# Norms by tile in the prologue of an attention and expert block, and weights of the first experts by another queue

### Which function is being tuned?

```python
xn = _layernorm(x, axis=-1)
x = x + _L0_attn_ref(xn, W_attn, b_attn, W_proj, b_proj) + _L0_ffn_ref(xn, choice_w, w1, w2)

# attention: per head, causal softmax of q k / sqrt(8), times v, then a projection
att = softmax(where(causal, einsum('bhqd,bhkd->bhqk', q, k) * scale, -inf))
y = einsum('btc,dc->btd', einsum('bhqk,bhkd->bhqd', att, v), W_proj) + b_proj

# experts: each takes its 512 best tokens by router probability
probs = softmax(einsum('bsd,ed->bse', x, choice_w))
G, I = top_k(swapaxes(probs, -1, -2), k)          # x_in: the rows I of x
h = silu(einsum('bekd,edf->bekf', x_in, w1))
out = zeros_like(x).at[b_idx, I].add(G[..., None] * einsum('bekf,efd->bekd', h, w2))
```

### What does the change do?

- The norms are made tile by tile: each product puts the 16 heads' norms of one tile of 128 tokens onto its own 16 partitions of one bank, so that one maximum over the bank gives all tiles' maxima. Running maxima are then taken in one row on one partition, and the roots and shifts are made for all tiles in two pieces.
- The first chunk's shifts are copied straight from `shift` into `q_aug`, in 16 transfers. The rows of zeros and ones are copied in early, in place of a fill of all `k_aug`.
- The parts are stored in three pieces, (0, 512), (512, 1024), (1024, 2048). All stores stand before the staging of the second chunk.
- The first parts are cast from the bank on ScalarE; remainders are made on VectorE alone (before, GpSimd made some).
- The products with the value weights and the router's logits are moved apart from the queries and keys, and spread through the prologue. Fourteen products of the identity run on TensorE while the inputs load.
- The input's first chunk is loaded, then the weights, then its other chunks.
- The first four experts' weights are loaded by the sync queue, behind the staging of the first group. GpSimd gathers for experts 0 and 1 first, for expert 2 once the first expert's tokens are transposed, and then three ahead.

```diff
+            load_x(0)
             sp.dma_start(w_rows[:, 0:3, :], w_attn.rearrange("(i p) c -> p i c", p=P)).then_inc(s_w, 16)
...
+            for c in range(1, NC):
+                load_x(c)
...
+            store_parts(0)
             sp.wait_ge(s_xn, NC)
             sp.dma_start(xn_dram.rearrange("(n p) c -> p n c", p=P), xn[:, :, :]).then_inc(s_xnsent, 16)
...
+            store_parts(1)
+            sp.wait_ge(s_dram[0], 16 * N_PIECE_DMAS)
             stage_products(sp, 0, chunk(0), s_stage_q[0])
             stage_k(sp, 0, chunk(0), s_stage_k[0])
-            store_shifts(1, s_dram[1])
+            sp.wait_ge(s_shift, 1)
+            for h in range(HG):
+                for n in range(TPC):
+                    sp.dma_start(q_aug[HALF * (h % 2) + ROWS:HALF * (h % 2) + ROWS + 1, h // 2, P * n:P * (n + 1)],
+                                 shift[H * n + h:H * n + h + 1, 0, :]).then_inc(s_stage_q[0], 16)
+            for i in range(2):
+                sp.dma_start(shift_rows[:, 0, i * T // 2:(i + 1) * T // 2].rearrange("h (m t) -> m h t", t=P),
+                             shift[:, i, :]).then_inc(s_shiftsent, 16)
+            store_parts(2)
+            sp.wait_ge(s_shiftsent, 16 * (1 + 2))
             sp.wait_ge(s_flag, 1)
...
-            stage_shifts(sp, 0, chunk(0), s_stage_q[0])
-            store_parts(1, range(3), s_dram[1], (N, 2 * N))
-            sp.wait_ge(s_dram[1], 16 * (N_PIECE_DMAS[1] - 6))
+            sp.wait_ge(s_dram[1], 16 * N_PIECE_DMAS)
             stage_q(sp, 0, chunk(1), s_stage_q[1])
             stage_k(sp, 0, chunk(1), s_stage_k[1])
-            store_parts(1, range(3), s_dram[1], (2 * N, T))
-            sp.wait_ge(s_dram[1], 16 * N_PIECE_DMAS[1])
+            sp.wait_ge(s_dram[2], 16 * N_PIECE_DMAS)
             for c in range(2, NC):
                 stage_q(sp, 0, chunk(c), s_stage_q[c])
                 stage_k(sp, 0, chunk(c), s_stage_k[c])
             sp.dma_start(total_dram.rearrange("(n p) c -> p n c", p=P), x_sb[:, :, :]).then_inc(s_basesent, 16)
+            for e in range(XB):
+                sp.dma_start(w1_x[:, e, :], w1[e]).then_inc(s_wx[e], 16)
+                sp.dma_start(w2_x[:, e, :, :], w2[e].rearrange("(f p) c -> p f c", p=P)).then_inc(s_wx[e], 16)
...
             # GpSimd
-            pool.memset(k_aug[:, :, :], 1.0).then_inc(s_const, 1)
...
-                pool.dma_start(w1_x[:, i, :], w1[e]).then_inc(s_got[i], 16)
-                pool.dma_start(w2_x[:, i, :, :], w2[e].rearrange("(f p) c -> p f c", p=P)).then_inc(s_got[i], 16)
+                if e >= XB:
+                    pool.dma_start(w1_x[:, i, :], w1[e]).then_inc(s_got[i], 16)
+                    pool.dma_start(w2_x[:, i, :, :], w2[e].rearrange("(f p) c -> p f c", p=P)).then_inc(s_got[i], 16)
...
-            for e in range(XB):
-                fetch(e)
+            fetch(0)
+            fetch(1)
+            pool.wait_ge(s_xgT, 1)
+            fetch(2)
...
-                if e + XB < E:
-                    fetch(e + XB)
+                if e + 3 < E:
+                    fetch(e + 3)
...
             # ScalarE, at the end of its prologue
+            act.wait_ge(s_norm, 2 * NC)
+            act.wait_ge(s_keycol, 1)
+            for i in range(2):
+                act.activation(bound[:, i, :], flat(7)[:, (2 + i) * P:(3 + i) * P], ACT.Sqrt,
+                               scale=key_col[:, i:i + 1]).then_inc(s_mb, 1)
...
             # VectorE, in the middle of its prologue
+            dve.wait_ge(s_norm, 2 * NC)
+            dve.reduce_max(most[:, :, :], flat(7).rearrange("p (s i t) -> p s i t", s=2, i=2), AX.X)\
+               .then_inc(s_cols, 1)
+            remainder(3, 0)
+            remainder(3, 1)
+            dve.wait_ge(s_const, 3)
+            dve.wait_ge(s_rows, 1)
+            rows = flat(0)[0:1, :].rearrange("o (s n h) -> o s n h", s=2, h=H)
+            small_step(dve.tensor_copy(key_row[:, 0, PRE:, :], rows[:, 0, :, :]))
+            for i, w in enumerate((1, 2, 4, 8)):
+                last = dve.tensor_tensor(key_row[:, (i + 1) % 2, PRE:, :], key_row[:, i % 2, PRE:, :],
+                                         key_row[:, i % 2, PRE - w:PRE + NT - w, :], ALU.max)
...
+            dve.wait_ge(s_mb, 2)
+            dve.tensor_scalar(shift[:, :, :], bound[:, :, :], -1.02, None, ALU.mult).then_inc(s_shift, 1)
...
             # TensorE: the prologue's order after
+            for i in range(WARM):
+                pe.matmul(flat(6)[:, 0:P], ident[:, :], ident[:, :], start=True, stop=True)
...
+            queries_and_keys(0)
+            transpose_xn(2)
+            queries_and_keys(1)
+            transpose_xn(3)
+            pe.wait_ge(s_const, 3)
+            norms(0)
+            queries_and_keys(2)
+            norms(1)
+            queries_and_keys(3)
+            logits(0)
+            value_products(0)
+            norms(2)
+            logits(1)
+            value_products(1)
+            norms(3)
...
+            logits(2)
...
+            value_products(2)
+            logits(3)
+            value_products(3)
```

More of the change, by code:

```diff
@@ L180, in block_kernel @@
         row_shift = sb("row_shift", [P, NSH, HG * NT], BF16)
[L181 to L185, removed]
+        NB = P // H
+        head_sel = sb("head_sel", [P, 2 * P - H], BF16)
+        bound = sb("bound", [P, 2, P])
+        shift = sb("shift", [P, 2, P], BF16)
         m_space = sb("m_space", [P, T])
[L187 removed]
         causal = sb("causal", [P, P])
         probs = sb("probs", [P, PB, HG, N])
[L190 removed]
         sq = probs[:, 0, :, :].rearrange("p h n -> p (h n)").bitcast(BF16).rearrange("p (s t) -> p s t", s=2)
@@ L271, in block_kernel @@
         s_pool = sem("pool_step")
-        s_fmax = sem("bound_max_ready")
-        s_fall = sem("bound_max_shared")
+        s_cols = sem("column_maxima_ready")
+        s_rows = sem("maxima_rows_product")
+        s_keyrow = sem("key_maxima_row_ready")
+        s_keycol_ps = sem("key_maxima_spread")
+        s_keycol = sem("key_maxima_column_ready")
+        s_small = sem("vector_small_step")
+        s_ones = sem("key_shift_rows_set")
         s_flag = sem("bounds_judged")
@@ L298, in block_kernel @@
         s_sq = sem("squares_ready")
-        s_norm = [sem(f"{x}_norms_product") for x in ("key", "query")]
-        s_mm = sem("bound_squared_ready")
+        s_norm = sem("norms_product")
         s_mb = sem("bound_ready")
@@ L303, in block_kernel @@
         SIDES = ("k", "q")
-        s_cast = [[sem(f"{x}_part_cast{i}") for i in range(2)] for x in SIDES]
-        s_rem = [[sem(f"{x}_remainder{i}") for i in range(2)] for x in SIDES]
-        s_dram = [sem(f"parts_in_dram{i}") for i in range(2)]
+        s_cast = [[sem(f"{x}_part_cast{i}") for i in range(NC)] for x in SIDES]
+        s_rem = [[sem(f"{x}_remainder{i}") for i in range(NC)] for x in SIDES]
+        s_dram = [sem(f"parts_in_dram{i}") for i in range(NP)]
+        s_shiftsent = sem("shifts_in_dram")
         s_restage = sem("first_rows_restaged")
-        s_early = sem("parts_in_dram_for_maxima")
-        s_kmax = sem("key_norms_read")
-        s_cmax = sem("chunk_bound_max_ready")
         s_stage_q = [sem(f"q_staged{c}") for c in range(NC)]
@@ L335, in block_kernel @@
         s_got = [sem(f"expert_loaded{i}") for i in range(XB)]
+        s_wx = [sem(f"first_weights_loaded{i}") for i in range(XB)]
         s_xgT_ps = sem("gathered_transposed")
@@ L401, in _, with load_x @@
             x_t = x[0].rearrange("(n p) c -> p n c", p=P)
-            for c in range(NC):
+            def load_x(c):
                 sp.dma_start(x_sb[:, TPC * c:TPC * (c + 1), :], x_t[:, TPC * c:TPC * (c + 1), :])\
                   .then_inc(s_x[c], 16)
+            load_x(0)
             sp.dma_start(w_rows[:, 0:3, :], w_attn.rearrange("(i p) c -> p i c", p=P)).then_inc(s_w, 16)
@@ new lines, in _ @@
+            for a in range(2):
+                sp.dma_start(q_aug[HALF * a + ROWS + 1:HALF * a + KR, :, chunk(0)],
+                             zeros[0:NSH - 1, :].unsqueeze(1).broadcast_to([NSH - 1, HG // 2, N]))\
+                  .then_inc(s_stage_q[0], 16)
+                sp.dma_start(k_aug[SHIFTS[a], :, :].rearrange("r p (m t) -> r (p m) t", t=P),
+                             ones_pp[0:NSH, :].unsqueeze(1).broadcast_to([NSH, HG // 2 * NT, P]))\
+                  .then_inc(s_ones, 16)
@@ L419, in store_part @@
+            def store_part(i, side, part):
                 rows = [r for r, p in enumerate((K_PART, Q_PART)[side]) if p == part]
                 step = rows[1] - rows[0] if len(rows) > 1 else 1
-                a, b = cols or PIECES[i]
-                sp.wait_ge(s_cast[side][i], part + 1)
+                a, b = PIECES[i]
+                for c in range(a // N if part < 2 else b // N - 1, b // N):
+                    sp.wait_ge(s_cast[side][c], part + 1)
                 sp.dma_start(part_rows[side, :, rows[0]:rows[-1] + 1:step, a:b],
@@ L424, in store_part, with store_parts @@
```

(222 more changed lines are left out.)

115 lines of the change are left out of this document (42 added, 73 removed).

### Where does the old version spend its time?

How to read it: one execution, slowest core, us unless ns; L and a number is a source line. 1 busy time by engine, 2 the same in 40 slices (tenths; PEclk the granted TensorE clock), 3 DMA queues, 4 the chain that set the end, 5 groups by cost and what they waited for, 6 DMA issues and landing times.

```text
span 349.0 us, 6205 instructions
## 1 busy us (share of the span) xinstructions
PE 304.8 (87%) x2430; PEld 104.7 (30%) x2430; DVE 188.1 (54%) x406; ACT 288.6 (83%) x328; POOL 123.0 (35%) x122
## 2 busy tenths in 40 slices
PE   1785859788899899996999899999999999999982
PEld 0452712212112333321133322323133242423262
DVE  5939975876867979640316453261236443433164
ACT  1197759789999999994998889898999989899920
POOL 8420200750000000048838667384827015242400
PEclk9999559899999999996999999999999999999998
DMA  6036269488101311014333524143424204040318
GB/s 181 0 114 187 66 212 370 142 202 104 56 28 43 93 40 56 3 41 115 111 99 70 153 42 90 23 73 92 67 89 80 73 32 64 8 89 1 31 49 255
DMA packets 35745, 31.78 MB, mean 91 GB/s; under 512 B 3704, under 2 KB 30544, under 8 KB 35712
## 3 DMA queue, kind: packets, MB, share of 16 engines
q1 hardware_dynamic: 27248, 24.00, 21.4%
q0 software_dynamic: 8464, 7.35, 13.6%
HBM read 14.36 MB, written 16.97 MB: 90 GB/s over the span
## 4 chain that ended last, share of the span: by engine, by line
PE 54%; DVE 17%; ACT 14%; issue 8%; DMA 4%; POOL 1%; SPq 1%; ACTq 0%; DVEq 0%
PE bank L1234 26%; PE bank L1216 13%; ACT probs L743 11%; PE bank L1290 5%; DVE probs L1057 4%; PE bank L1283 3%; PE bank L1178 2%; PE bank L1276 1%; DMA xn<-total_dram 1%; POOL parts L627 1%; DVE passed L942 1%; DVE above L954 1%; PE bank L1142 1%; DMA x_sb<-in_L_attn_x_dram 1%; DVE xn L776 1%
## 5 line engine op out<-in xcount | busy, mean ns | idle before, releaser
L743 ACT ACTIVATE probs<-bank 128x1024 f32<-128x1024 f32 x272 | 255.5, 1061 | 22.9 <-PE bank L1216 22.1
L1234 PE MATMUL bank<-probs,v_grp 128*32 128x512 f32 (+3 forms) x1280 | 150.4, 552 | 9.3 <-DVE probs L1057 8.7
L1216 PE MATMUL bank<-q_aug,k_aug 51*128 51x512 bf16 (+3 forms) x640 | 89.0, 357 | 3.7 <-ACT probs L743 2.0
L652 POOL DMA_INDIRECT total_dram<-m_space,token x32 | 52.0, 1626 | 70.2 <-DVE m_space L1043 62.9
L1057 DVE TENSOR_TENSOR probs<-probs,causal 128x512 f32<-128x512 f32 (+1 forms) x80 | 45.4, 590 | 41.8 <-ACT probs L743 41.8
L627 POOL DMA_INDIRECT parts<-xn_dram,token x32 | 32.6, 1020 | 86.0 <-DVE gate L1024 76.6
L1216 PEld LDWEIGHTS bank<-q_aug,k_aug 51*128 51x128 bf16 x640 | 22.2, 95 | 117.9 <-ACT probs L743 91.2
L1234 PEld LDWEIGHTS bank<-probs,v_grp 128*32 128x32 f32 x1280 | 27.4, 110 | 60.9 <-issue 32.5
L1033 DVE COPY m_space<-bank 128x512 f32<-128x512 f32 x16 | 11.0, 690 | 27.5 <-PE bank L1283 27.5
L1043 DVE TENSOR_TENSOR m_space<-bank,gate 128x512 f32<-128x512 f32 x8 | 5.5, 690 | 30.4 <-PE bank L1290 30.4
L1078 DVE COPY y_acc<-bank 128x512 f32<-128x512 f32 x16 | 11.1, 691 | 16.9 <-PE bank L1234 16.9
(11 more groups left out here) (133 smaller groups left out, 223.2 us busy)
## 6 DMA issues: line engine op xcount, KB each, us to landing
y_dram<-y_acc SPq DMA_DIRECT2D x16, 256.0 KB, 2.4
q_aug<-product_dram SPq DMA_DIRECT2D x32, 96.0 KB
k_aug<-product_dram SPq DMA_DIRECT2D x32, 96.0 KB, 2.2
w_x<-in_L_ffn_w_dram POOLq DMA_DIRECT2D x16, 128.0 KB, 2.8
product_dram<-parts SPq DMA_DIRECT2D x4, 384.0 KB, 2.9
product_dram<-parts SPq DMA_DIRECT2D x6, 256.0 KB, 3.2
product_dram<-parts SPq DMA_DIRECT2D x2, 768.0 KB, 5.6
x_sb<-in_L_attn_x_dram SPq DMA_DIRECT2D x4, 256.0 KB, 3.8
```

The lines of the kernel that those rows point to most:

```text
L652: pool.indirect_dma_start(total_dram, bass.IndirectOffsetOnAxis(ap=token[:, e, t:t + 1], axis=0), y_exp[:, e % 2, t, :], None, compute_op= ...
L743: act.activation(dst, src, ACT.Exp, scale=SCALE).then_inc(s_exp, 1)
L1216: last = pe.matmul(scores[(NU * g + u) % SB][:, a, at:at + width], k_aug[HEAD_ROWS[a], p, j * P:(j + 1) * P], q_aug[HEAD_ROWS[a], p, c * N ...
L1234: last = pe.matmul(acc[32 * h:32 * h + 32, first:first + width], v_grp[:, g % 2, j, h, :], probs[:, (NS * g + k) % PB, h, at:at + width], ...
```

### How long did it take before?

| | before |
|---|---|
| time, median of 3 runs | 351.82 us (351.46 to 352.18) |
| the profiled execution's own time | 350.69 us |
| its span | 349.0 us |
| TensorE matmul busy | 304.8 us (87%) |
| ScalarE busy | 288.6 us (83%) |
| VectorE busy | 188.1 us (54%) |
| GpSimd busy | 123.0 us (35%) |
| mean granted TensorE clock | 0.958 |

### What did the forecast say?

Bound by a VectorE, TensorE and sync-queue chain until the first exponential, then by ScalarE and TensorE. Start nothing, second and third chunks about 0, experts 1.5 gained: 351.8 - 1.5 = 350.3 us, range 346.5 to 354.0.

### Did it help?

The kernel now needs 0.89% more time.

The changed kernel takes 354.13 us (median of 11 runs, 353.09 to 355.52), the kernel before 351.64 us in the same comparison (median of 11). The ratio is 1.0089, with a 95% interval of 1.0062 to 1.0115: slower by 0.9%, 2.5 us between the medians, against a forecast of 350.3 (range 346.5 to 354.0).

The account below looks back on a forecast made before the run.

Parts of the forecast that it names:

- the cost of the sixteen copies: First chunk's start, sync queue: two issues took 0.60 us, so sixteen cost 4.8 us; scores at 43.6, nothing gained.
- The estimate that the shifts would be ready near 37 us: First chunk's start: shifts ready near 37 us, as new maxima take about as long as the old.
- The third term: First chunk's start: 1.8 us from issue to first scores, added to 37 and 4.8 to give 43.6.
- The second chunk: Stores ahead of its staging take 11 us from 42.7 to 53.7; it starts near 55, not 52.06: 3 us lost.
- The third chunk: Staged in time, so TensorE's 1.95 us idle and slow running behind it go: worth 2 to 3 us.
- The experts: First expert: weights loaded early leave only the gathers' landing, about 1.5 us gained; gathering three ahead still in time.
- The way to slower that was named: Copies and stores hold second chunk 5 us back, third chunk and experts return 3.5: 353.3 us; slower had chance 0.32.

Follow-up runs that it names:

- both edits: Changed kernel with two transfers for the first chunk's shifts and the last 1,024 columns' stores behind the second chunk's staging: 346.36 us, ratio 0.9858 to the kernel before.

### Why was the prediction wrong?

**The main cause.** The changed kernel is slower because the sync queue's list holds back the second chunk of scores. Sixteen one-row copies took 11.16 us to issue, and six stores of the last 1,024 columns, which the second chunk does not need, stood ahead of that chunk's staging. The second chunk's first exponential came at 58.07 us in place of 52.71, 5.36 late; the end of the span was 2.5 us late. This is shown by undoing each part alone: with the sixteen copies replaced by two transfers by way of DRAM the kernel took 347.5 us, with the stores alone moved behind the staging 349.0 us, against 354.1 with both and 351.6 before. The second chunk then started at 53.13 and 53.61. The first chunk's own 1.95 us are not the copies' alone: with the copies replaced it started no earlier (47.44 us against 46.46), held by a branch in TensorE's queue (4.64 us) and by shifts that went out 2.5 us later in that profile.

**The step that failed: the cost of the sixteen copies.** The prediction said "two such issues took 0.60 us, so sixteen cost 4.8 us", and so expected nothing at the first scores. The price was taken from transfers of three rows from DRAM. The sixteen took 0.70 us each, 11.16 in all, 6.4 more than forecast. The estimate that the shifts would be ready near 37 us was wrong the other way: they went out at 33.5. The third term, 1.8 us from issue to first scores, priced no transfer: in the kernel before, the logits held TensorE until then. Behind the copies' last issue it was 1.13. The errors partly met, by luck, and the first scores came at 45.81 (33.52 + 11.16 + 1.13) in place of the 43.6 forecast.

**The second chunk: the right place, priced at 3 us, worth 7.** That the stores stood ahead of the staging was seen, with 3 us lost as the price. The second chunk started 5.36 us late, because the stores started at 46.26 in place of 42.7: 6.4 us later for the copies, 3.5 earlier for the shifts, 0.7 later for what stands between. From the stores' start to the second chunk's first scores it took 11.2 us (46.26 to 57.41), near the 12.3 forecast (42.7 to 55), but for another reason: the forecast's 11 us were taken from the kernel before, where the queue went on to wait until the stores had landed. The changed kernel does not wait for that ahead of the second chunk. Its 11.2 us are 6.26 of issuing, 2.1 more until the staging is issued (1.12 of them the loading of the flag) and 2.8 from there to the scores; that the two agree is luck. And a term was put at nothing: the second chunk also ran slower, at a granted clock of 0.82 in place of 0.95, so that by the 13th exponential the kernel was 6.97 us behind. That the clock is all of this last 1.6 us was not tried.

**The third chunk: right.** The prediction had 2 to 3 us back, because the third chunk's rows would come in time and TensorE would not run slowly behind a wait. The lag fell from 6.97 us at the 13th exponential to 4.26 at the 26th, 2.7 us, and was still 4.26 at the experts' first gather. From 65 to 70 us the granted clock was 1.00 in place of 0.70, and the wait for these rows was gone.

**The experts: right.** Forecast 1.5 us; from the first gather to the transposes the traces show 1.05 us less (8.47 to 7.42), and 1.0 more came back by the last exponential. The experts' part alone, on the kernel before, took 349.74 us, 2.0 us less (interval 1.2 to 2.8). Gathering three ahead in place of four was not late.

**The sum.** The prediction had 3 lost, 3 back and 1.5 gained. The two traces have 6.97 lost, 2.7 back in the third chunk, 2.0 with the experts and 0.3 lost behind the last exponential: 2.5 more. So the miss of about 4 us is the second chunk's 3 that became 7. The way to slower that was named (the copies and the stores hold the second chunk 5 us back, 353.3) is what happened; it was given too small a chance, because the issue price was read from another form of transfer.

**What both repairs together show.** With two transfers and the stores moved, the kernel took 346.4 us, not the 342 to 344 expected: TensorE's branch to the exact path, not taken, held its queue for 3.76 us once the copies no longer hid it. With the branch left out as well it took 343.5 us (four runs, 341.9 to 347.8): the first exponentials came 4.45 us earlier than with the branch, and the gain in time is likely but not clear of noise. Moving a wait out of the branch's body changed nothing (345.7 us, the branch 3.62 us).

### What carries over to other kernels?

Count the transfers on a queue, not only their bytes: sixteen copies of 256 bytes cost 11.2 us in the queue that the first scores wait for, and two transfers by way of DRAM, with the round trip, were done 5.2 us after the shift went out (36.00 to 41.23). Price an issue by a row of the same form, and if there is none, give the range of the forms that are there. In a queue that runs in order, put what the next consumer needs ahead of bulk stores, and when a wait goes, look for what it was hiding.

### What did the runs show of the hardware?

A transfer's issue time does not follow its bytes alone. Per issue on the sync queue: 0.30 us for three rows of shifts from DRAM, 0.66 us for one row from DRAM (1.32 for two, with the copies replaced), 0.70 us for one row of 256 bytes within the on-chip memory, 0.71 us for 128 rows of 256 bytes to DRAM. What sets it was not tried.

TensorE's branch, not taken, took 0.48 us in the kernel before and 0.47 with the experts' part alone, but 3.36 to 4.64 us in every kernel with the rebuilt prologue that kept it. In the stretch of the branch with both edits (41.6 to 45.4 us) the DMA view has one transfer on the instruction queue q8, and so it has in each of the other four dear ones; in the branch of the kernel before (41.2 to 41.7) it has none. Which engine that queue feeds the view does not say.

```profile
q8 instruction: 1, 0.02, 2.1%
```

The Trainium skill, "Runtime: NRT & Kernel Launch", section "Instruction fetch mechanics", says that a jump to a place outside the instructions already fetched forces a fetch of that page before the engine goes on; skipping the body is such a jump where the code behind it has not been fetched. The two prices and the transfer agree with it; that the place of the branch in TensorE's program is what differs was not tried.
